# Short probability-value units in threes, and 24 row maxima moved into the first feed-forward layer

## The diff under test

Three parts. (1) `blocks` names groups of units: units 1, 2, 3 and units 9, 10, 11 now stand at one place in the list, 0.07 of a group behind the last exponential of the three, so that TensorE takes them one after another. (2) That second half of the last tile of the first layer now computes 72 spans in 54 banks instead of 48 spans in 48 banks: all of group 0 and the first half of group 1, with spans that share a bank in one visit; group 0's own list keeps 48 spans. (3) At the seam the statistics of the layer norm stand between the first score fills instead of ahead of all reductions, with the items that hang on them three fills later; the last two pieces of the query and key parts move by half a place; and near the end of attention the residuals of the second token tile alternate with the low parts of the transposed input.

```diff
@@ -602,6 +602,9 @@
                     offset += self.spans[-1][4]
         self.NS = len(self.spans)
         self.HALF = self.NS // 2
+        self.AHEAD = self.NS + self.HALF
+        banks = [(n, next(m for m in range(n, self.NS) if self.last_of[m])) for n in range(self.NS) if self.first_of[n]]
+        self.ahead_in = [(0, n, m) for n, m in banks] + [(1, n, m) for n, m in banks if m < self.HALF]
         units = [(kt, P * kt, BANK - P * kt) for kt in range(BANK // P)]
         units += [(kt, max(BANK, P * kt), T - max(BANK, P * kt)) for kt in range(QT)]
         heads_of = {BANK: 1, 3 * P: 1, 2 * P: 2, P: HPG}
@@ -616,20 +619,30 @@
     def order(self, g):
 
         first, second = range(self.HALF), range(self.HALF, self.NS)
-        rows = [(1, n) for n in first] if g == 0 else []
-        rows += [(1, n) for n in second]
+        rows = [(1, n) for n in second]
         before = len(rows)
         rows += [(2, n) for n in first]
         exps = [self.units[u][2] * heads + 60 for u, _, heads in self.fills]
         work = [self.spans[n][4] + 80 for _, n in rows]
         masked_lag, plain_lag, turn_lag = (0.14, 0.10, 0.20) if g else (0.10, 0.07, 0.14)
+        block_lag = 0.07
         items, weighed = [], []
         for n in range(self.NF):
             items.append((sum(exps[:n]) / sum(exps), ("scores", n, 0)))
         for u, (kt, q0, _) in enumerate(self.units):
             at = sum(exps[:self.filled[u] + 1]) / sum(exps) + (masked_lag if q0 == P * kt else plain_lag)
             weighed.append(max(at, weighed[-1] if weighed else 0))
-            items.append((weighed[u] % 1, ("weigh", -int(weighed[u]), u)))
+        for block in self.blocks(g):
+            last = block[-1]
+            if last > block[0]:
+                at = sum(exps[:self.filled[last] + 1]) / sum(exps) + block_lag
+                at = max(at, weighed[block[0] - 1] if block[0] else 0)
+                for u in block:
+                    weighed[u] = at
+                for u in range(last + 1, len(weighed)):
+                    weighed[u] = max(at, weighed[u])
+        for u, at in enumerate(weighed):
+            items.append((at % 1, ("weigh", -int(at), u)))
         for n, (to, span) in enumerate(rows):
             items.append((sum(work[:n]) / sum(work), ("row_max", to, span)))
         items = [item for _, item in sorted(items, key=lambda x: x[0])]
@@ -650,13 +663,18 @@
             self.lags = [item for item in mine]
         return items
 
+    def blocks(self, g):
+
+        return [[0], [1, 2, 3], [4], [5], [6], [7], [8], [9, 10, 11]]
+
     def beside(self, g):
 
         QC = self.QC
         if g == 0:
-            return [(at, ("scale", j, 0)) for j, at in enumerate((7, 8, 9, 10))] + \
-                   [(at, ("x1", j, 0)) for j, at in enumerate((11, 13, 15, 17))] + \
-                   [(at, ("product", QC + 1, k)) for k, at in enumerate((22, 25, 28, 31))]
+            return [(at, ("stats", j, 0)) for j, at in enumerate((1, 2, 3, 4))] + \
+                   [(at, ("scale", j, 0)) for j, at in enumerate((10, 11, 12, 13))] + \
+                   [(at, ("x1", j, 0)) for j, at in enumerate((14, 16, 18, 20))] + \
+                   [(at, ("product", QC + 1, k)) for k, at in enumerate((24, 27, 30, 33))]
         if g > QC + 1:
             return []
         c, shift = g - 1, 4 if g == 1 else 0
@@ -667,8 +685,8 @@
     def place_maxima(self):
 
         free = [(-self.SRING + n, self.SM + n) for n in range(self.SRING)]
-        released = self.NS
-        self.number = {(0, n): n for n in range(self.NS)}
+        released = self.AHEAD
+        self.number = {divmod(n, self.NS): n for n in range(self.AHEAD)}
         self.sm, self.after, held = {}, {}, {}
 
         def take(use):
@@ -797,28 +815,27 @@
     def key_rows(self, dve, slot):
         self.nc.vector.memset(self.k[slot][SROWS:P, :], -1.0).then_inc(self.key_rows_ready, 1)
 
-    def columns(self, g, n):
-
-        first, keys = self.plan.offset[n] if g else 0, self.plan.spans[n][4]
-        return slice(first, first + keys)
+    def columns(self, n):
+
+        return slice(self.plan.offset[n], self.plan.offset[n] + self.plan.spans[n][4])
 
     def row_max(self, pe, g, n, bank):
 
         _, hh, qt, k0, keys = self.plan.spans[n]
         self.wait_loaded(pe, g, n)
-        self.nc.tensor.matmul(self.psum[:, bank, self.columns(g, n)], self.q[g % SLOTS][0:SROWS, hh, P * qt:P * qt + P],
+        self.nc.tensor.matmul(self.psum[:, bank, self.columns(n)], self.q[g % SLOTS][0:SROWS, hh, P * qt:P * qt + P],
                               self.k[g % SLOTS][0:SROWS, k0:k0 + keys], start=True, stop=True).then_inc(self.sm_ps, 1)
 
     def reduce(self, dve, g, n, bank):
 
         plan = self.plan
         column, _, _, k0, keys = plan.spans[n]
-        scores, to = self.psum[:, bank, self.columns(g, n)], self.rowmax[:, column:column + 1]
+        scores, to = self.psum[:, bank, self.columns(n)], self.rowmax[:, column:column + 1]
         if n == 0 and g:
             dve.wait_ge(self.m_parts, g)
         if (g, n) == (0, 0):
             dve.wait_ge(self.const_ready, 4)
-        scored = plan.NS * g + n + (1 if plan.last_of[n] or not g else 2)
+        scored = plan.NS * g + n + (1 if plan.last_of[n] else 2)
         if column >= plan.RMAX:
             dve.wait_ge(self.sm_ps, scored)
             self.nc.vector.tensor_reduce(to, scores, mybir.AxisListType.X, ALU.max).then_inc(self.sm_free, 1)
@@ -949,17 +966,16 @@
             return (*merge.slots[2], *merge.slots[3])
         return merge.slots.get(at, ())
 
-    MAXIMA_FROM, MAXIMA_T_AT = 15, 32
+    MAXIMA_FROM, MAXIMA_T_AT = 15, 30
 
     def uses_at(t, at):
 
-        if t == NGROUP - 1 and MAXIMA_FROM <= at < MAXIMA_FROM + plan.NS / STEP:
+        if t == NGROUP - 1 and MAXIMA_FROM <= at < MAXIMA_FROM + len(plan.ahead_in) / STEP:
             n = STEP * int(at - MAXIMA_FROM)
-            return [("row_max", n + 2, 0)] if at % 1 else [("row_max", n, 0), ("row_max", n + 1, 0)]
+            turned = [("maxima_T", 0, 0)] if at == MAXIMA_T_AT else []
+            return [("row_max", n + 2, 0)] if at % 1 else turned + [("row_max", n, 0), ("row_max", n + 1, 0)]
         if at % 1:
             return []
-        if (t, at) == (NGROUP - 1, MAXIMA_T_AT):
-            return [("maxima_T", 0, 0)]
         here = [("merge", n, 0) for n in jobs(t, at)]
         if t == 1 and at in (0, 1, 2):
             here += [("weights", 2 * at, 0), ("weights", 2 * at + 1, 0)]
@@ -980,12 +996,17 @@
             first_use[t, at] = len(uses)
             uses += [use for use in uses_at(t, at) if use[0] != "merge" or use[1] >= WeightMerge.EARLY]
 
+    def released_spans(n):
+
+        g, _, last = plan.ahead_in[n]
+        return plan.number[g, last] + 1
+
     def released(use):
 
         kind, a, b = use
         return {"merge": (merge.job_low, a + 1), "weights": (heads.w_low, a + 1),
                 "x": (norm.low_done, TILES * a + b + 1), "x1": (norm1.low_done, TILES * a + b + 1),
-                "v": (heads.v_done, a + 1), "row_max": (maxima.sm_free, a + 1),
+                "v": (heads.v_done, a + 1), "row_max": (maxima.sm_free, released_spans(a)),
                 "maxima_T": (maxima.st_free, 1),
                 "product": (heads.vT_done, a + 1) if b == QC + 1 else (heads.cos_done, (QC + 1) * a + b + 1)}[kind]
 
@@ -1126,7 +1147,9 @@
             elif kind == "product":
                 heads.product(pe, a, b, bank)
             elif kind == "row_max":
-                maxima.row_max(pe, 0, a, bank)
+                g, first, last = plan.ahead_in[a]
+                for span in range(first, last + 1):
+                    maxima.row_max(pe, g, span, bank)
             elif kind == "maxima_T":
                 maxima.transpose(pe, 0, bank)
             else:
@@ -1268,9 +1291,15 @@
                 elif kind == "product" and b <= QC:
                     heads.rotate(dve, a, b, bank)
                 elif kind == "row_max":
-                    maxima.reduce(dve, 0, a, bank)
-                    if a == plan.NS - 1:
+                    g, first, last = plan.ahead_in[a]
+                    for span in range(first, last + 1):
+                        maxima.reduce(dve, g, span, bank)
+                    if (g, last) == (0, plan.NS - 1):
                         maxima.cut(dve, 0, plan.NS)
+            if t and at in (15.5, 16.5):
+                n = (QC + 1) * (t - 1) + QC + 1 - Heads.LAG + int(at) - 15
+                heads.rest_of(dve, n)
+                heads.last_part(dve, n)
             if at % 1:
                 return
             if t == NGROUP - 1 and at in (9, 18, 21):
@@ -1301,10 +1330,6 @@
                 dve.wait_ge(stored, 16 * TILES * t)
                 for j in range(TILES):
                     norm1.scale(dve, t - 1, j)
-            if t and at in (15, 16):
-                n = (QC + 1) * (t - 1) + QC + 1 - Heads.LAG + at - 15
-                heads.rest_of(dve, n)
-                heads.last_part(dve, n)
 
```

(22 more changed lines are left out.)

## What the kernel has to compute

```python
x = x + 0.5 * ffn(layernorm(x))          # 2048 tokens, width 512, hidden 1376
q, k, v = heads(layernorm(x))            # 32 query heads, 8 key heads, width 16, rotary
scores = q @ k.T / sqrt(16)              # (2, 8, 4, 1024, 1024), causal
attn = softmax(scores)
x = x + (attn @ v) @ Wo.T
x = x + 0.5 * ffn(layernorm(x))
```

## The kernel as it stood

| what | before |
| --- | --- |
| median of 3 executions | 1380.61 us (1380.6 to 1381.05) |
| the profiled execution: its own time, its span | 1381.12 us, 1379.1 us |
| busy over the span: TensorE, VectorE, ScalarE, GpSimd | 1340.5, 754.0, 522.6, 287.4 us |
| mean granted clock of TensorE | 0.994 |
| chain of waits and work that ended last | TensorE 91%, VectorE 4% |
| first layer, 470 to 490 us: TensorE, VectorE busy | 19.72, 11.61 us |
| seam, 500 to 504 us: TensorE, VectorE busy | 1.44, 3.85 us |

### Profiler output for the unedited kernel

How to read it: one execution, slowest core, us unless ns; L and a number is a source line. 1 busy time by engine, 2 the same in 40 slices (tenths; PEclk the granted TensorE clock), 3 DMA queues, 4 the chain that set the end, 5 groups by cost and what they waited for, 6 DMA issues and landing times.

```text
span 1379.1 us, 19574 instructions
## 1 busy us (share of the span) xinstructions
PE 1340.5 (97%) x7017; PEld 871.5 (63%) x7017; DVE 754.0 (55%) x1954; ACT 522.6 (38%) x992; POOL 287.4 (21%) x315
## 2 busy tenths in 40 slices
PE   4999999999999999999999999999999999999999
PEld 3788888888887643333333333334688888888887
DVE  5443534435355679888899999994532222222212
ACT  3322212112112125677777777776311211111111
POOL 1111143124124120333322112211112111111111
PEclk9999999999999989999999999999999999999999
DMA  6212104154013410443233542446570020200100
GB/s 179 92 38 72 61 12 130 65 213 141 1 49 96 84 38 1 70 71 63 52 54 55 96 123 42 67 114 183 176 282 0 4 89 1 91 2 0 61 1 30
DMA packets 95648, 103.28 MB, mean 75 GB/s; under 512 B 50640, under 2 KB 58832, under 8 KB 94784
## 3 DMA queue, kind: packets, MB, share of 16 engines
q1 hardware_dynamic: 92112, 101.68, 27.3%
q10 hardware_dynamic: 3440, 0.36, 0.2%
HBM read 67.08 MB, written 34.41 MB: 74 GB/s over the span
## 4 chain that ended last, share of the span: by engine, by line
PE 91%; DVE 4%; issue 2%; ACT 1%; ACTq 1%; SPq 1%; DMA 0%; POOLq 0%; POOL 0%; DVEq 0%
PE psum L1833 17%; PE psum L1180 17%; PE psum L1717 10%; PE psum L809 9%; PE psum L1156 9%; PE psum L1696 9%; PE psum L1807 9%; PE psum L463 4%; PE psum L1431 3%; PE psum L340 2%; DVE masked_scores L830 1%; PE psum L475 1%; PE psum L254 1%; DVE rowmax L824 1%; PE psum L244 1%
## 5 line engine op out<-in xcount | busy, mean ns | idle before, releaser
L1866 ACT ACTIVATE probs<-psum 128x512 f32<-128x512 f32 (+1 forms) x608 | 311.5, 581 | 128.6 <-PE psum L1696 126.3
L830 DVE CUSTOM_DVE_ANT_0 masked_scores<-psum,mask 128x128 bf16<-128x128 f32 (+3 forms) x512 | 233.1, 484 | 35.8 <-PE psum L809 32.8
L809 PE MATMUL psum<-k_stack,q_stack 96*128 96x512 bf16 (+3 forms) x768 | 233.9, 332 | 7.0 <-DVE rowmax L830 3.6
L1696 PE MATMUL psum<-q_stack,k_stack 98*128 98x512 bf16 (+1 forms) x608 | 220.4, 374 | 0.3 <-ACT probs L1866 0.3
L824 DVE TENSOR_REDUCE rowmax<-psum 128x1 f32<-128x512 f32 x256 | 175.9, 687 | 13.7 <-PE psum L809 10.4
L1717 PE MATMUL psum<-probs,v_ones 128*32 128x512 f32 (+3 forms) x1536 | 164.3, 500 | 0.4 <-POOL probs L1650 0.4
L809 PEld LDWEIGHTS psum<-k_stack,q_stack 96*128 96x128 bf16 x768 | 73.6, 98 | 128.5 <-DVE rowmax L830 36.7
L1650 POOL TENSOR_SCALAR_AFFINE_SELECT probs<-probs 128x512 f32<-128x512 f32 x128 | 82.4, 644 | 329.1 <-ACT probs L1866 305.2
L2037 DVE SCALAR_TENSOR_TENSOR ffn_hid<-ffn_hid,psum 128x512 f32<-128x512 f32 (+1 forms) x44 | 30.2, 686 | 187.5 <-ACT ffn_hid L1900 187.5
L1656 POOL TENSOR_TENSOR ffn_hidL<-ffn_hid,ffn_hidH 128x512 fp32r<-128x512 f32 (+1 forms) x44 | 56.8, 1292 | 337.5 <-ACT ffn_hidH L1906 337.5
L1696 PEld LDWEIGHTS psum<-q_stack,k_stack 98*128 98x128 bf16 x608 | 57.6, 98 | 98.7 <-ACT probs L1866 67.1
(11 more groups left out here) (157 smaller groups left out, 2572.6 us busy)
## 6 DMA issues: line engine op xcount, KB each, us to landing
q_stack<-q_parts SPq DMA_DIRECT2D x90, 128.0 KB, 4.3
q_parts<-parts SPq DMA_DIRECT2D x48, 128.0 KB, 1.8
ffn_x<-L_attn_x SPq DMA_DIRECT2D x4, 1024.0 KB, 6.0
ffn_res<-L_attn_x SPq DMA_DIRECT2D x4, 1024.0 KB, 7.4
x<-ffn_res SPq DMA_DIRECT2D x16, 256.0 KB, 2.1
context<-ctx_out SPq DMA_DIRECT2D x64, 64.0 KB, 2.4
o_res<-x SPq DMA_DIRECT2D x4, 1024.0 KB, 5.7
ctx_sb<-context SPq DMA_DIRECT2D x16, 256.0 KB, 6.5
```

The lines of the kernel that those rows point to most:

```text
L809: self.nc.tensor.matmul(self.psum[:, bank, self.columns(g, n)], self.q[g % SLOTS][0:SROWS, hh, P * qt:P * qt + P], self.k[g % SLOTS][0:SRO ...
L830: self.nc.vector.tensor_tensor_reduce(out=self.unused[:, n % plan.SRING, 0:keys], in0=scores, in1=self.mask[:, BANK - keys:BANK], scale=1. ...
L1696: nc.tensor.matmul(st_tile(g, n), k[slot][0:MROWS, P * kt:P * kt + P], q[slot][0:MROWS, hh:hh + together, q0:q0 + w], start=True, stop=Tru ...
L1866: nc.scalar.activation(probs_tile(g, u)[:, hh:hh + together, 0:units[u][2]], st_tile(g, a), ACT.Exp, scale=DH ** -0.5).then_inc(st_free, 1)
```

## Forecast, written ahead of the run

The prediction took TensorE to bound the kernel in steady attention. From 1380.6 us it took 11 for the threes and 8 for the seam, added 2.5 for first-layer waits: about 1364 us, range 1355 to 1374.

## Timing with the edit

The kernel now needs 1.2% less time.

The kernel takes 1364.44 us (median of 4 executions, 1363.84 to 1365.88), against 1380.71 us before in the same comparison: 16.3 us less, a ratio of 0.9883 with a 95% interval of 0.9868 to 0.9899. The profiled execution took 1364.53 us and has a span of 1362.5 us.

What follows compares the result with a forecast made beforehand.

Steps and rivals of the forecast that it cites:

- short units in threes: Attention, 16 groups: units 1, 2, 3 and 9, 10, 11 back to back save 64 switches, 6 to 14 us, taken as 11.
- seam, with the products moved into the first layer: Between the layers, 490 to 540 us: with 24 maxima gone and statistics spread, most of 10 us go, taken as 8.
- new waits in the first layer: First layer: 24 more spans fit VectorE on average, but bunched they cost 2 to 3 us of TensorE waits.
- residuals near the end: Near 980 us: the reordered residuals bring at most 1.4 us.
- What bounds the kernel: Steady attention: TensorE, busy 100.00 of 100 us, is the bound, so shortening its own sequence shortens the run.
- The price per switch: Switch into a probabilities-times-values unit: 0.09 us lost before it, 0.13 more fixed in it; 0.09 to 0.22 us each.
- the ring of two: First layer: 24 more spans, 18 more banks, enter through a ring of two banks.
- The forecast's way to a slower run: Mask waits of 0.5 us in each of 32 blocks (16 us), first layer VectorE-bound, 8 us more: near 1386 us.

## Review

### Why the prediction was right in the sum, and where its terms were not

The forecast was 1364 us, and 1364.4 us was measured. The main cause of the gain is that TensorE switches less often between full-width bf16 products and the f32 products of probabilities and values in four column groups: about 10 of the 16.3 us. The other 6 come from the seam where the first feed-forward layer ends and attention begins, by 24 row maxima less on VectorE. The forecast had the seam too large and charged waits in the first layer that did not come, and these two errors largely cancelled. That the sum met the time to 0.4 us is luck in part; its terms were off by about 1 to 2.5 us each.

| term | forecast, us | measured between marks of the two traces, us |
| --- | --- | --- |
| short units in threes | -11 | -10.1 |
| seam, with the products moved into the first layer | -8 | -6.1 |
| new waits in the first layer | +2.5 | 0 |
| residuals near the end | left out (at most -1.4) | -1.4 |
| unchanged code behind attention | none | +1.0 |

**What bounds the kernel.** That TensorE's own sequence is the bound in attention held: it is busy 100.00 of 100 us before and after, and a plain group fell from 26.57 to 25.85 us. With the threes put into the kernel before and nothing else, the time was 1370.5 us against 1380.8, 10.2 us less.

**The threes, forecast 11 us, measured 10.1.** The price per switch was read rightly. Three units back to back take 1.44 us where they took 1.71 us apart, and two entries of 0.09 us go too: 0.45 us for a three, 0.9 us for a group. With the same threes begun at the same place but two or three score and maximum products put between their units, the kernel took 1377.5 us and a group 26.81 us. So it is the switch that costs, and not where the three begins. Two things took part of it back. The group became only 0.72 us shorter, as single steps some products behind a three grew by up to 0.11 us, with no releaser named; what they waited for stays open. And the first two groups gained nothing with the threes alone, because TensorE waits for VectorE there, while the forecast counted the switches of all 16 groups.

The Trainium skill, TensorEngine Tiling (Array Packing), section "Key Properties", says that a change of tiling mode, and not just of tile, drains the array. The trace agrees with a price at that change, 0.09 us on the way in and 0.13 us beyond its columns in each unit, and a trace of the first layer speaks against the mixing of types alone as its cause. There bf16 products for the maxima stand among f32 ones and both use the full width:

```profile
466.40 0.39 PE L1179 MATMUL psum<-downH,ffn_hidL 128*128 128x512 f32 x1
466.63 0.39 PE L826 MATMUL psum<-k_stack,q_stack 96*128 96x512 bf16 x1
466.67 0.59 PE L1179 MATMUL psum<-downH,ffn_hidH 128*128 128x512 f32 x1
467.10 0.40 PE L1179 MATMUL psum<-downL,ffn_hidH 128*128 128x512 f32 x1
```

The three products of 512 columns take 0.70 us from 466.40 to 467.10, and three f32 ones at the layer's 0.23 us each would take 0.69: no more than about 0.02 us for the way there and back. The f32 products of the units differ from these in more than their width (the trace has two records for each head's product, and here one), and no run changed the width alone, so which part of the switch costs stays open.

**The seam, forecast 8 us, measured 6.1.** The two stretches up to the transpose of group 2's maxima, which mark the end of the seam on TensorE, came to 570.86 us before and 564.75 after. The mechanism was named rightly, the load of 72 reductions on VectorE, and the size was wrong: the forecast let most of TensorE's idle time go with the low clock. TensorE's waits at the seam hardly changed, 5.9 us before and 5.7 us after; what vanished is the fall of the clock, worth about 5.2 us. With the 24 maxima left in group 0 but the statistics spread, the kernel took 1371.6 us, 7.2 us more than the whole change (1.5 of them for residuals that were not reordered there), and the clock fell, although the longest wait was 1.1 us instead of 2.9. With the maxima moved but the statistics ahead of the reductions, it took 1365.9 us. So the maxima carry the term, and the order of the statistics adds about 1.5 us, only once the maxima are gone. The threes have no part in it: with products put between their units the seam was as short, 61.11 us from the first score product against 61.16.

**The first layer, forecast 2 to 3 us of new waits, measured none.** TensorE waited there for VectorE's maxima 2.2 us before and 2.2 us after, although VectorE was busy 13.89 us of the 20 us from 470 us on, instead of 11.61. Who waited for whom in the first layer, before (415 to 500 us) and after (415 to 504 us):

```profile
PE psum L809 <- DVE rowmax L824: 2.0, 2, 1.0
PE psum L809 <- DVE rowmax L830: 0.2, 1, 0.2
```

```profile
PE psum L826 <- DVE rowmax L841: 1.3, 4, 0.8
PE psum L826 <- DVE rowmax L847: 0.9, 1, 0.9
```

The layer ends 3.85 us later, which is the moved products alone: 24 spans hold 9216 columns, 18 times the 0.22 us of a 512-column step, 4.0 us. The forecast counted 18 more banks for the ring of two. But the layer had given each span a visit of its own before, 48 of them, and now has 54, as spans that share a bank go in one visit: the ring is used 6 times more, and not 18. The move of the last query and key pieces by half a place acts there too and was not measured by itself.

**The residuals near the end, forecast at most 1.4 us and left out of the sum.** From the last unit to the second layer it takes 28.18 us instead of 29.62; the two kernels without this edit took 29.66 us each, the two others with it 28.11 and 28.16 us. The wait of 1.4 us for a residual, this one before, is gone, as the upper bound had it:

```profile
PE psum L1431 <- DVE o_res L1946: 1.4, 1, 1.4
```

**The forecast's way to a slower run** was that the last short unit waits 0.5 us for its mask in each three, and that the first layer loses 8 us more at its two banks. Neither occurred: in the plain groups TensorE has no wait for a mask of GpSimd, though the lag had been cut from 0.14 to 0.07 of a group, and the waits of the first layer stayed at 2.2 us.

The marks are from one trace of each kernel, and their sum, 16.6 us, is the difference of the two spans; the medians differ by 16.3 us. Differences of 1 us and less between kernels are near the spread of a kernel's executions, up to 2.0 us, and the traces of identical code in the two feed-forward layers differ by up to 1.4 us; the 1.5 us of the statistics is to be read with that.

### What to carry to other kernels

Where one engine is busy all the time, look at the steps from start to start, not at its busy time: a product that steps 0.31 us where its like steps 0.22, or a short one that takes 0.35 us for 128 columns where each further 128 take 0.22, shows a fixed price that the order of the work can save. Keep operations of one shape and one tiling together as far as the buffers allow, and take the short ones, for which the fixed price is the largest share. At a seam, count the work of the engine that is waited for before reordering it: spreading a long wait brought nothing while VectorE had 72 reductions to do, and 1.5 us when it had 48.

### What the runs showed of the hardware

The granted clock fell without a long gap. In the kernel with the statistics spread and 72 spans, TensorE's longest wait was 1.1 us, and the clock went to 1.2 GHz near 506.6 us, after waits of 0.72, 0.81 and 0.64 us and ahead of the one of 1.12 us: a score product of 384 columns that starts at 506.51 us takes 0.46 us where its like take 0.33, and the mean of 0.76 over the 5 us from 504 us says the same if the clock fell once. In the 5.5 us up to 506.5 us TensorE was busy 3.28 us. In the kernel after, with waits of 0.72 us and less, it was busy 3.51 us of the 5 us from 504 us, against 2.71 in the other kernel, and the clock stayed at 2.4 GHz. The Trainium skill, TensorE: Matmul & The Clock Gate, section "What's actually happening", says that the ratio of clock pulses is set by how busy TensorE has been recently; the traces of these two kernels agree with that.

Stretches of these two kernels, the one with 72 spans first, the kernel after second:

```profile
501.00:506.50 5.50, 3.28 (x15) 0.74 (x13) 5.50 (x15) 3.01 (x6) 0.64 (x1) 1.00 0.64 125
504.00:509.00 5.00, 2.71 (x10) 0.64 (x10) 4.85 (x16) 1.47 (x3) 1.37 (x3) 0.76 0.09 9
```

```profile
504.00:509.00 5.00, 3.51 (x19) 1.35 (x16) 5.00 (x15) 4.20 (x9) 0.87 (x2) 1.00 0.79 193
```

Three f32 units in the same four column groups follow one another almost without a gap: 768 columns in 1.44 us, where the slope of 0.22 us for 128 columns makes 1.32, so only one fixed price of about 0.12 us is left of three.
